# Attention and soft mixture of experts on one core: scores and sigmoids alternate by one pair of heads in place of two

## The edit

`scores` and `sigmoid` get the pair `t` as an argument and do one pair per call. On TensorE each call pair is pulled apart, and other work is put between: the combine or dispatch transposes, a weighted sum, the projection of v, the token transposes. The exceptions for the slot `j == 3` go: there the scores and sigmoids of `u = 1` and `u = 2` and the qk projection stood later than in other slots. Dispatch transposes at `j == 3` now stand ahead of the last scores, and the slot inputs at `j == 1` behind them; the copy of the slot inputs on ScalarE moves behind the last sigmoid. Nothing is computed that was not computed before, and nothing less.

```diff
-    def sigmoid(i, s, u):
-
-        for t in range(2):
-            act.wait_ge(sc_ready, per_slot(i, 2 * (4 * s + u) + t + 1, 8))
-            if t == 0 and u % 2 == 0 and s >= 1:
-
-                act.wait_ge(pv_done, per_slot(i, 4 * (s - 1) + u + 2, 4))
-            nc.scalar.activation(res[:, u, 2 * t:2 * t + 2, :], score_ps[t][:, :, :], ACT.Sigmoid,
-                                 bias=-THRESH * SHARP, scale=SHARP).then_inc(sig_done, 1)
+    def sigmoid(i, s, u, t):
+
+        act.wait_ge(sc_ready, per_slot(i, 2 * (4 * s + u) + t + 1, 8))
+        if t == 0 and u % 2 == 0 and s >= 1:
+
+            act.wait_ge(pv_done, per_slot(i, 4 * (s - 1) + u + 2, 4))
+        nc.scalar.activation(res[:, u, 2 * t:2 * t + 2, :], score_ps[t][:, :, :], ACT.Sigmoid,
+                             bias=-THRESH * SHARP, scale=SHARP).then_inc(sig_done, 1)
...
         if attn:
-            sigmoid(i, s, 0)
+            sigmoid(i, s, 0, 0)
...
-
-        if attn and j != 3:
-            sigmoid(i, s, 1)
+        if attn:
+            sigmoid(i, s, 0, 1)
+        if attn:
+            sigmoid(i, s, 1, 0)
+        if attn:
+            sigmoid(i, s, 1, 1)
...
-        if attn and j == 3:
-            sigmoid(i, s, 1)
...
-
-        if attn:
-            sigmoid(i, s, 2)
+        if attn:
+            sigmoid(i, s, 2, 0)
...
+        if attn:
+            sigmoid(i, s, 2, 1)
...
-        b = s // TC - 3
-        if batch_ok(b) and j == 1:
-            act.wait_ge(slot_ready, per_batch(i, b + 1))
-            nc.scalar.activation(slotT[:, :, :, bass.ds(per_batch(i, b), 1), :].rearrange("p k e b s -> p k e (b s)"),
-                                 f1[:, :].rearrange("p (k e s) -> p k e s", k=KC, s=S), ACT.Copy, scale=1.0 / W_SCALE)\
-                .then_inc(slot_copied, 1)
...
-
-        if attn:
-            sigmoid(i, s, 3)
+        if attn:
+            sigmoid(i, s, 3, 0)
...
+        if attn:
+            sigmoid(i, s, 3, 1)
+        b = s // TC - 3
+        if batch_ok(b) and j == 1:
+            act.wait_ge(slot_ready, per_batch(i, b + 1))
+            nc.scalar.activation(slotT[:, :, :, bass.ds(per_batch(i, b), 1), :].rearrange("p k e b s -> p k e (b s)"),
+                                 f1[:, :].rearrange("p (k e s) -> p k e s", k=KC, s=S), ACT.Copy, scale=1.0 / W_SCALE)\
+                .then_inc(slot_copied, 1)
...
-    def scores(i, s, u):
+    def scores(i, s, u, t):

         b, j = s // TC, s % TC
         half, k = j // 2, 2 * (j % 2) + u // 2
-        if j == 0 and u == 0:
+        if j == 0 and u == 0 and t == 0:
             pe.wait_ge(stk_copied, per_slot(i, 2 * TC * (b + 1), 2))
-        for t in range(2):
-            if 2 * (4 * s + u) + t >= 2:
-
-                pe.wait_ge(sig_done, per_slot(i, 2 * (4 * s + u) + t - 1, 8))
-            pair = 4 * half + 2 * (u % 2) + t
-            for odd in range(2):
-                rows = slice(64 * odd, 64 * odd + 64)
-                last = nc.tensor.matmul(score_ps[t][:, odd, :], stack[rows, b % 2, 1, pair, k * P:(k + 1) * P],
-                                        stack[rows, b % 2, 0, pair, :], start=True, stop=True,
-                                        tile_position=(64 * odd, 0))
-            last.then_inc(sc_ready, 1)
+        if 2 * (4 * s + u) + t >= 2:
+
+            pe.wait_ge(sig_done, per_slot(i, 2 * (4 * s + u) + t - 1, 8))
+        pair = 4 * half + 2 * (u % 2) + t
+        for odd in range(2):
+            rows = slice(64 * odd, 64 * odd + 64)
+            last = nc.tensor.matmul(score_ps[t][:, odd, :], stack[rows, b % 2, 1, pair, k * P:(k + 1) * P],
+                                    stack[rows, b % 2, 0, pair, :], start=True, stop=True,
+                                    tile_position=(64 * odd, 0))
+        last.then_inc(sc_ready, 1)
...
         if attn:
-            scores(i, s, 0)
+            scores(i, s, 0, 0)
         if j in (1, 3) and batch_ok(b - 3):
             transpose_combine(i, s, b - 3, j // 2)
         if j == 0 and batch_ok(b - 3):
             transpose_dispatch(i, s, b - 3, 1)
+        if attn:
+            scores(i, s, 0, 1)
         if chunk_ok(s - 1):
             weighted_sum(i, s - 1, 2)

-        if attn and j != 3:
-            scores(i, s, 1)
+        if attn:
+            scores(i, s, 1, 0)
         if chunk_ok(s - 1):
             weighted_sum(i, s - 1, 3)
+        if attn:
+            scores(i, s, 1, 1)
         if chunk_ok(s + 4) and j == 0:
             stacks(i, s + 4)
         if chunk_ok(s - 6) or chunk_ok(s - 7):
@@ -907,35 +912,31 @@
         if chunk_ok(s + 4) and j != 0:
             stacks(i, s + 4)

-        if attn and j != 3:
-            scores(i, s, 2)
-        if attn and j == 3:
-            scores(i, s, 1)
+        if attn:
+            scores(i, s, 2, 0)
         if chunk_ok(s + 7):
             project_v(i, s + 7)
+        if attn:
+            scores(i, s, 2, 1)
         if chunk_ok(s - 6):
             logits(i, s - 6)
-        if attn and j == 3:
-            scores(i, s, 2)
         if attn and j in (0, 2):
             gates(i, s)
+        if j == 3 and batch_ok(b - 2):
+            transpose_dispatch(i, s, b - 2, 0)
+        if attn:
+            scores(i, s, 3, 0)
+            weighted_sum(i, s, 0)
+        if chunk_ok(s + 8):
+            transposes(i, s + 8)
+        if attn:
+            scores(i, s, 3, 1)
         if j == 1 and batch_ok(b - 3):
             slot_inputs(i, s, b - 3)
-        if j == 3 and batch_ok(b - 2):
-            transpose_dispatch(i, s, b - 2, 0)
-        if attn:
-            weighted_sum(i, s, 0)
-
-        if attn:
-            scores(i, s, 3)
-        if chunk_ok(s + 8):
-            transposes(i, s + 8)
-        if chunk_ok(s + 7) and j != 3:
+        if chunk_ok(s + 7):
             project_qk(i, s, s + 7)
         if attn:
             weighted_sum(i, s, 1)
-        if chunk_ok(s + 7) and j == 3:
-            project_qk(i, s, s + 7)
         if chunk_ok(s - 4):
```

More of the change, by code:

```diff
@@ L908, in slot @@
                         stacks(i, s + 4)
-                    if attn and j != 3:
-                        scores(i, s, 2)
-                    if attn and j == 3:
-                        scores(i, s, 1)
+                    if attn:
+                        scores(i, s, 2, 0)
                     if chunk_ok(s + 7):
                         project_v(i, s + 7)
+                    if attn:
+                        scores(i, s, 2, 1)
                     if chunk_ok(s - 6):
                         logits(i, s - 6)
-                    if attn and j == 3:
-                        scores(i, s, 2)
                     if attn and j in (0, 2):
                         gates(i, s)
-                    if j == 1 and batch_ok(b - 3):
-                        slot_inputs(i, s, b - 3)
                     if j == 3 and batch_ok(b - 2):
@@ L926, in slot @@
                     if attn:
+                        scores(i, s, 3, 0)
                         weighted_sum(i, s, 0)
-                    if attn:
-                        scores(i, s, 3)
                     if chunk_ok(s + 8):
                         transposes(i, s + 8)
-                    if chunk_ok(s + 7) and j != 3:
+                    if attn:
+                        scores(i, s, 3, 1)
+                    if j == 1 and batch_ok(b - 3):
+                        slot_inputs(i, s, b - 3)
+                    if chunk_ok(s + 7):
                         project_qk(i, s, s + 7)
```

## The program it belongs to

```python
# x: (16, 512, 256); 16 heads of 16; 16 experts with 16 slots, hidden 64
xn = layernorm(x) * ln_w + ln_b
q, k = l2norm(heads(xn @ Wq)), l2norm(heads(xn @ Wk))
v = heads(x @ Wv)
align = einsum('bhtd,bhsd->bhts', q, k)                  # the score products
resonance = sigmoid((align - 0.29514) * 15.0)
modulation = resonance * (q @ gq)[..., :, None] * (k @ gk)[..., None, :]
collapse = einsum('bhts,bhsd->bhtd', modulation, v)      # the weighted sums
x = layernorm(x + merge(collapse) @ Wo + bo)
# soft mixture of experts, slots taken per batch
y = layernorm(x) * gamma + beta
logits = einsum('bnd,des->bnes', l2norm(y) * scale, l2norm(mu))
dispatch, combine = softmax(logits, tokens), softmax(logits, slots)
slot_in = einsum('bnd,bnes->besd', y, dispatch)
slot_out = gelu(slot_in @ w1 + b1) @ w2 + b2
x = layernorm(x + einsum('besd,bnes->bnd', slot_out, combine))
```

## Where the time went without the edit

| what | number |
|---|---|
| median time | 1154.5 us (3 runs, 1152.53 to 1154.54) |
| profiled execution, its time and span | 1157.58 us, span 1155.8 us |
| TensorE matmuls busy | 978.9 us, 85% |
| VectorE busy | 908.2 us, 79% |
| ScalarE busy | 793.8 us, 69% |
| GpSimd busy | 614.1 us, 53% |
| sigmoids, 512 of 128x1024 | 497.8 us busy, 1041 ns each, 117.4 us idle ahead of them |
| score matmuls, 1024 of 64x512 | 170.4 us busy, 387 ns each, 27.1 us idle ahead of them |
| weighted sums, 2048 records | 271.7 us busy, 609 ns each |

### Profiler output for the unedited kernel

How to read it: one execution, slowest core, us unless ns; L and a number is a source line. 1 busy time by engine, 2 the same in 40 slices (tenths; PEclk the granted TensorE clock), 3 DMA queues, 4 the chain that set the end, 5 groups by cost and what they waited for, 6 DMA issues and landing times. The chain is left out here.

```text
span 1155.8 us, 23410 instructions
## 1 busy us (share of the span) xinstructions
PE 978.9 (85%) x7188; PEld 473.5 (41%) x7188; DVE 908.2 (79%) x2961; ACT 793.8 (69%) x1224; POOL 614.1 (53%) x495
## 2 busy tenths in 40 slices
PE   2669999999999899989998999999999897467784
PEld 0333333444444344434444444444444333244673
DVE  2797789989898889888989798989898654533676
ACT  0138877979797879786978697979797885331244
POOL 1676677666666566666666656666666112100132
PEclk9689999999999999999999999999999898667898
DMA  3000001011111111111111111111001003616796
GB/s 86 22 15 28 29 29 32 29 38 38 40 37 41 34 38 38 38 39 38 38 38 39 33 38 38 39 39 40 29 29 33 29 28 84 200 37 236 255 368 232
DMA packets 75846, 74.74 MB, mean 65 GB/s; under 512 B 13392, under 2 KB 73552, under 8 KB 75600
## 3 DMA queue, kind: packets, MB, share of 16 engines
q1 hardware_dynamic: 63024, 63.55, 17.6%
q10 hardware_dynamic: 12704, 9.70, 2.7%
HBM read 43.87 MB, written 29.36 MB: 63 GB/s over the span
## 5 line engine op out<-in xcount | busy, mean ns | idle before, releaser
L498 ACT ACTIVATE res<-score 128x1024 f32<-128x1024 f32 x512 | 497.8, 1041 | 117.4 <-PE score L649 117.1
L416 POOL TENSOR_TENSOR rn<-sums,minus_half 128x32 f32<-128x32 f32 x64 | 362.5, 5664 | 202.9 <-DVE sums L1094 202.9
L666 PE MATMUL coll_ps<-res,vpad 128*32 128x512 f32 x2048 | 271.7, 609 | 0.0
L649 PE MATMUL score<-stack 64*128 64x512 f16 x1024 | 170.4, 387 | 27.1 <-ACT res L498 20.1
L649 PEld LDWEIGHTS score<-stack 64*128 64x128 f16 x1024 | 36.9, 94 | 183.0 <-ACT res L498 133.7
L416 POOL TENSOR_TENSOR rstd<-var_eps,minus_half 128x1 f32<-128x1 f32 x64 | 39.7, 621 | 103.3 <-DVE var_eps L1031 103.3
L1065 DVE COPY stack<-f 128x1024 f16<-128x1024 f16 x128 | 82.1, 683 | 11.2 <-PE f L708 10.1
L416 POOL TENSOR_TENSOR xrn<-xss,minus_half 128x1 f32<-128x1 f32 x64 | 36.4, 569 | 95.7 <-DVE xss L1193 95.7
L708 PE MATMUL f<-ident,hl 128*128 128x128 f16 x1024 | 73.2, 224 | 8.6 <-DVE zT_lo L1048 7.1
L1150 DVE TENSOR_TENSOR y<-b,xr 128x256 f32<-128x256 f32 x60 | 25.3, 422 | 66.2 <-PE b L775 66.2
L1450 ACT ACTIVATE res<-qk,oshift,orstd 128x256 f32<-128x256 f32 x64 | 33.2, 589 | 62.9 <-POOL oshift L1471 41.6
(11 more groups left out here) (205 smaller groups left out, 2142.4 us busy)
## 6 DMA issues: line engine op xcount, KB each, us to landing
xs<-in_L_attn_x_dram SPq DMA_DIRECT2D x64, 128.0 KB, 2.1
xr<-in_L_attn_x_dram SPq DMA_DIRECT2D x64, 128.0 KB, 2.1
x_scratch<-x SPq DMA_DIRECT2D x64, 128.0 KB, 1.7
combine_scratch<-combT SPq DMA_DIRECT2D x32, 256.0 KB, 2.5
out_dram<-res ACTq DMA_DIRECT2D x16, 512.0 KB, 4.8
slot_out_scratch<-res SPq DMA_DIRECT2D x32, 128.0 KB
coll<-slot_out_scratch SPq DMA_DIRECT2D x16, 256.0 KB, 7.0
logit<-x_scratch SPq DMA_DIRECT2D x6, 512.0 KB, 5.4
```

The costliest lines, as they stand in the source:

```text
L416: return nc.gpsimd.tensor_tensor(dst, src, minus_half[:, 0:n], ALU.pow)
L498: nc.scalar.activation(res[:, u, 2 * t:2 * t + 2, :], score_ps[t][:, :, :], ACT.Sigmoid, bias=-THRESH * SHARP, scale=SHARP).then_inc(sig_d ...
L649: last = nc.tensor.matmul(score_ps[t][:, odd, :], stack[rows, b % 2, 1, pair, k * P:(k + 1) * P], stack[rows, b % 2, 0, pair, :], start=Tr ...
L666: last = nc.tensor.matmul(coll_ps[32 * q:32 * q + 32, :], vpad[:, b % 2, k, pair, HD * odd:HD * odd + 2 * HD], res[:, 2 * (w // 2) + q // ...
```

## Forecast, written ahead of the run

TensorE was taken to set the pace, busy 53.14 us of a 58.00 us stretch. 1154.5 + 14 (net waits, 16 batches) + 10 (broken groups) gave about 1178 us, rounded down to 1176 us, range 1152 to 1193.

## Measured

Change in run time: +5.2%.

The kernel after takes 1213.94 us (median of 4 runs, 1211.75 to 1215.38) against 1154.52 us, a ratio of 1.0515 with a 95% interval of 1.0494 to 1.0537: 59 us slower.

What follows compares the result with a forecast made beforehand.

Steps and rivals of the forecast that it cites:

- broken groups keep 10 us of 26: About four splits a slot at 0.1 us, 26 us over 64 slots; existing waits hide over half, 10 us kept.
- 0.8 us a batch gained: First and third slots: second score pair's wait for its sigmoid goes, 0.4 us from each, 0.8 us a batch.
- the fourth slot loses 1.1 us: Fourth slot: TensorE stands 2.4 us for the late first sigmoid; 1.3 us replaces later waits, 1.1 us lost.
- the second slot loses 0.6 us: Second slot: qk projection right behind the slot inputs needs their 0.60 us copy, covered before; 0.6 us lost.

## Afterwards

### Why the prediction had the direction right and the size wrong

The four kinds of slots (j = 0 to 3) are called first to fourth here, and the length of one runs from its first score matmul to that of the next slot.

**The forecast was 1176 us, at most 1193 us; the kernel took 1213.9 us.** TensorE does set the pace, no work was added, and the change is slower, as forecast. The main cause of the loss, with the change built up from its name, is that pulling the score pairs apart costs time by itself: with the pairs pulled apart and everything else in its old order the kernel was 2.3% or 26 us slower (1182.6 against 1157.4 us). With the slot inputs moved behind the last scores as well it was 3.8% slower (1197.0 against 1153.3 us); with the fourth slot ordered like the others on top, which is the change, 5.15% (1213.9 against 1154.5 us). So the three steps cost 26, 17 and 16 us, by ratios to the kernel before in the same runs. Built up the other way round the order costs more and the split next to nothing; that is said at the end of this section. Before its rounding down, the forecast amounts to a gain of 3 us, a loss of 10 us and a loss of 18 us for them: 29 of the 38 us that it missed lie in the first.

**The step "broken groups keep 10 us of 26" failed.** The estimate of 26 us over 64 slots was fair, but over half was said to fall into waits that exist anyway. With the split alone the kernel was 26 us slower, and that is after all gains. One cut of a score group per slot, around the projection of v, with every sigmoid in place, cost 1.27%, or 15 us: 0.10 us going from the projection to scores and 0.10 us coming back, against 0.11 us between the starts of two full-array matmuls of different groups. Score matmuls use 64 rows of the array, the projection all 128. The Trainium skill, page "TensorEngine Tiling (Array Packing)", section "Key Properties", says: "Changing tiling mode (not just tile) drains the TensorE". The trace agrees that a change costs time, 0.10 us in each direction. How much of that is a drain it does not tell: at each change the weight load, 0.10 us long, also starts only with its matmul, where between matmuls of one shape it starts 0.10 us ahead. Counted in the timelines away from the loop's edge, TensorE changes between matmuls of the shapes 64x128, 128x128 and 128x32 (rows and columns of the array) 51 times a batch in the kernel before and 74 times with the pairs pulled apart alone. At 0.10 us each, 23 more would be 2.3 us (an estimate); the four slots together grew by 1.95 us. So most of the breaks stay. They hide only where a wait of TensorE stood right beside them: with the one cut per slot the second slots kept their length, because a wait of 0.30 us for VectorE's copy was gone, while the first slots grew by 0.42 us.

**The step "0.8 us a batch gained" failed too.** Half of it was to come from the first slot, from a wait of its second score pair for a sigmoid. The first slots of the kernel before have no such wait; away from the loop's edge their only one is for VectorE, 0.79 us ahead of the projection of v. In the third slot the 0.53 us wait of the second score pair for its sigmoid did go, as forecast. It came back two groups later. TensorE's timeline in the third slot of the kernel after:

```profile
514.47 0.39 PE L650 MATMUL score<-stack 64*128 64x512 f16 x2
514.79 1.06 PE L667 MATMUL coll_ps<-res,vpad 128*32 128x512 f32 x8
515.79 0.39 PE L650 MATMUL score<-stack 64*128 64x512 f16 x2
...
517.56 0.39 PE L650 MATMUL score<-stack 64*128 64x512 f16 x2
518.45 0.28 PE L726 MATMUL f<-wv_hi,zT_hi 128*128 128x256 f16 x1 [0.49 <-DVE stack L1066]
```

and the same place in the kernel before:

```profile
548.36 0.39 PE L649 MATMUL score<-stack 64*128 64x512 f16 x2
549.28 0.39 PE L649 MATMUL score<-stack 64*128 64x512 f16 x2 [0.53 <-ACT res L498]
549.60 1.06 PE L666 MATMUL coll_ps<-res,vpad 128*32 128x512 f32 x8
...
552.04 0.61 PE L649 MATMUL score<-stack 64*128 64x512 f16 x4
552.58 0.28 PE L725 MATMUL f<-wv_hi,zT_hi 128*128 128x256 f16 x1
```

TensorE gets to the projection of v sooner, but the projection waits for VectorE's copy of the stack, and the score pair of 0.22 us that used to stand in that wait is now behind the projection. 0.53 us of wait for ScalarE became 0.49 us of wait for VectorE. The slot is 13.21 us long in place of 12.67, and the first slot 14.30 in place of 13.61: a loss of 1.2 us a batch, breaks included, in the place of a gain of 0.8. It is part of the 26 us above.

**The step "the fourth slot loses 1.1 us" had the wait and its price right, and left out the clock.** The forecast of a 2.4 us stand is met by 2.31 us in the trace, and 1.3 us of it did replace other waits: those that the profile marks in this slot besides it came to 1.96 us with the old order and to 0.66 us with the new one. Without a fall of the clock the slot takes 16.7 us, 1.1 us over the 15.6 us that it takes with the pairs apart and its old order. These are two fourth slots of the same kernel after, one batch apart:

```profile
530.95 0.39 PE L650 MATMUL score<-stack 64*128 64x512 f16 x2 [2.31 <-ACT res L497]
531.27 1.07 PE L667 MATMUL coll_ps<-res,vpad 128*32 128x512 f32 x8
...
594.85 0.61 PE L650 MATMUL score<-stack 64*128 64x512 f16 x2 [2.31 <-ACT res L497]
595.39 1.93 PE L667 MATMUL coll_ps<-res,vpad 128*32 128x512 f32 x8
```

and the second of them in stretches of 1 us, with the granted clock behind the five engines:

```profile
593.00:594.00 1.00, 0.00 (x0) 0.00 (x0) 1.00 (x3) 0.99 (x2) 0.34 (x1) 1.00 0.00 0
...
595.00:596.00 1.00, 1.00 (x6) 0.20 (x8) 0.93 (x5) 1.00 (x2) 0.65 (x2) 0.50 1.02 297
...
598.00:599.00 1.00, 1.00 (x18) 0.99 (x17) 0.00 (x0) 1.00 (x2) 0.00 (x0) 0.96 0.00 0
```

The wait is the same 2.31 us. After one the clock stays at 1.00, after the other it is 0.50, 1.2 GHz, for some 3 us, and the weighted sum takes 1.93 us. Fourth slots away from the loop's edge fall into two groups, about 16.7 and about 18.1 us; four of nine are in the slow one in the profiled execution. So the fall adds 1.4 us where it comes, some 6 us in all (an estimate, 4 times 1.4). Why it comes behind some stands and not behind others of the same length stays open. The Trainium skill, page "TensorE: Matmul & The Clock Gate", Part 1, gives 1.2 GHz as the clock of an idle array and 2.4 GHz as that of a busy one. Both levels agree with the rows here: granted 0.50 and 1.00, and a weighted sum of 1.93 and 1.07 us. That the whole order of this slot cost 16 us, close to 16 times 1.1, is in part luck: the falls add to it, and in the first two batches, which have no exponentials beside their scores yet, the same order makes the slot 1.7 us shorter each time.

**The step "the second slot loses 0.6 us" was too small.** The qk projection waits for ScalarE's copy of the slot inputs, as forecast in kind. The slot grows by 0.97 us when only this is moved in the kernel before, and by 0.98 us on top of the split (16.02 to 17.00). The 0.60 us of the copy was taken as the whole wait. In the timeline of the kernel after the last of 24 slot-input matmuls starts at 508.37 us, where matmuls of this group start 0.11 us apart; the copy starts at 508.78 us and the projection at 509.43 us. From start to start that is 1.06 us in place of 0.11 us, so 0.95 us lost: the end of the matmul and both hand-overs stand in it beside the copy. The 0.79 us that the profile marks as idle leave out the modelled end of the matmul. The term was 10 us over 16 batches and measured 17 us.

**The pieces don't add, and their sizes hang on the order in which they are taken.** The fourth slot's order alone, with pairs together, cost 3.9% or 45 us, three times what it adds to the split (16 us). With pairs together TensorE must wait for two sigmoids ahead of the second weighted sum, 2.76 and 0.53 us, the clock fell in eight of nine of these slots, and they take 19.4 to 20.1 us; pulled apart, only the first pair stands ahead of it. In that slot alone the finer alternation does what a finer alternation should. Both changes of order with pairs together took 1210.6 us (4.85% slower), so the split on top of them costs just 3 us, which is within the noise of the two ratios. Either part alone, the split or the order, makes the kernel clearly slower.

### What to carry to other kernels

On a TensorE that is busy throughout, an interleaving has its own price: count the changes between matmuls of different shape in the array, take the price of one from the starts of neighbouring groups in the trace, and set it against waits that really go. Find each of these waits in the profile before it is counted as a gain, and look for the next wait behind it on the same engine, and for what small work fills that wait now. Take the price of a hand-over from start to start, not from the length of the work that is handed over. Be slow to place work that needs a late engine ahead of work that doesn't: here a stand of 2.31 us was followed by work at half the clock in four of nine slots.

### What the runs showed of the hardware that was not expected

- The granted clock fell to 0.50 after 2.31 us without a matmul in some slots and stayed at 1.00 in others of the same kernel; where it fell, some 3 us of dense work ran at half speed, and the slot was 1.4 us longer.
- A score pair of 64-row matmuls adds 0.22 us behind another pair, but 0.32 us to the next start when full-array work follows, and the last full-array matmul ahead of it takes 0.21 us in place of 0.11 us. Between the projection and the logits, both of full-array shape but of different tiles and banks, there is no such step.
- At such a change of shape the weight load starts with its matmul (382.21 us for both); between matmuls of one shape it starts 0.10 us ahead (381.90 and 382.00 us).
